# Selective scan: three bf16 parts of dt added by TensorE in three passes, and a sixteenth of x spread by TensorE

### What does this kernel compute?

```python
xz = x @ W_in
xp, z = jnp.split(xz, 2, axis=-1)
Bm, Cm = jnp.split(xp @ W_x, 2, axis=-1)
dt = jax.nn.softplus(xp @ W_dt + b_dt)
A = -jnp.exp(A_log)
def step(h, inp):
    x_t, dt_t, B_t, C_t = inp
    dA = jnp.exp(dt_t[..., None] * A)
    h = dA * h + (dt_t * x_t)[..., None] * B_t[:, None, :]
    y_t = jnp.einsum('bdn,bn->bd', h, C_t)
    return (h, y_t)
y = scan(step) + xp * D
y = y * jax.nn.silu(z)
return y @ W_out
```

### Which lines change?

The three parts of an element lie side by side in SBUF and DRAM (channel, part, token), so that a run in DRAM is 3 x 37 values where it was 37, and each of the two groups of partitions gets only its own 12 of each 24 channels, on 4 rows. TensorE adds the parts in three accumulating passes of two products of 444 columns, each with 4 rows of contraction, where one pass had products of 512 and 376 columns and 12 rows. The last half step of x of each image (444 of 7104 elements) is no longer in the broadcast load: four short rows are loaded and spread by TensorE with one float32 product per image into bank 7, and ScalarE copies it to `xs`. The sums of all images now share bank 6, with a wait on VectorE's taking of the image before. The 0/1 matrix is made in float32 with fewer instructions and copied to bf16.

```diff
-    bc_d = nc.dram_tensor("bc_rows", [B, ROWS, P, T], BF16).ap()
+    dt_d = nc.dram_tensor("dt_rows", [B, KI, P, 3, T], BF16).ap()
-        parts = sb("parts", [P, 3, KI, TOK], BF16)
+        parts = sb("parts", [P, KI, B, 3, T], BF16)
-                        act.copy(parts[:, 0, m, :], dt[:, m, :]).then_inc(s_hi, 1)
+                        act.copy(parts[:, m, :, 0, :], dt[:, m, :].rearrange("p (b t) -> p b t", t=T)).then_inc(s_hi, 1)
...
-        rows = sb3("rows_bc", [64, 2, P * T], BF16)
+        rows = sb3("rows_bc", [32 + KI, 2, C4, HG2, 3, T], BF16)
+        xr = sb3("x_short", [XR + KI, 2, HC])
...
-            return bank(2 * (n % 3), 2)[:, 0:COLS]
+            return bank(2 * (n % 3), 2)[:, BANK - HC:BANK + HC]
...
+            n = 2 * COLS - (HC if j == STEPS // 2 - 1 else 0)
+            src = x_d[b, 2 * u:2 * u + 2].rearrange("m p t -> (m p t)")[at:at + n]
+            eng.dma_start(xs[u * NS:(u + 1) * NS, 2 * j:2 * j + 2, :].rearrange("p s f -> p (s f)")[:, 0:n],
                           src.partition_broadcast(NS)).then_inc(s_x[j], 16)
...
+                    sp.dma_start(dt_d[b].rearrange("k p i t -> p k (i t)"),
+                                 parts[:, :, b, :, :].rearrange("p k i t -> p k (i t)")).then_inc(s_wr[b % 2], 16)
...
+                    src = dt_d[b].rearrange("k (c g f) i t -> g k c (f i t)", c=C4, g=2)
                     for g in range(2):
+                        sp.dma_start(rows[32 * g:32 * g + KI, b % 2, :, :, :, :].rearrange("k c f i t -> k c (f i t)"), src[g]).then_inc(s_rd[b % 2], 16)
+                    from_one(sp, s_px, b - 1)
+                    sp.dma_start(xr[XR:XR + KI, b % 2, :],
+                                 x_d[b, :, P - HG2:P, :].rearrange("m p t -> m (p t)")).then_inc(s_rd[b % 2], 16)
...
-                    for g, (x0, x1) in enumerate(((0, BANK), (BANK, COLS))):
-                        r = slice(32 * g, 32 * g + ROWS)
-                        mm = pe.matmul(decay_ps(n)[:, x0:x1], sel[r, c // (STEPS // 2), :],
-                                       rows[r, b % 2, at + x0:at + x1], start=True, stop=True)
+                    for i in range(3):
+                        for g in range(2):
+                            r = slice(32 * g, 32 * g + KI)
+                            mm = pe.matmul(decay_ps(n)[:, g * HC:(g + 1) * HC], sel_b[r, c // C4, :],
+                                           rows[r, b % 2, c % C4, :, i, :], start=(i == 0), stop=(i == 2))
                     mm.then_inc(s_pdt, 1)
+
+                def spread_x(b):
+                    pe.wait_ge(s_rd[b % 2], 48 * (b // 2 + 1))
+                    from_one(pe, s_xc, b)
+                    pe.matmul(bank(7)[:, 0:HC], sel[XR:XR + KI, 1, :], xr[XR:XR + KI, b % 2, :],
+                              start=True, stop=True).then_inc(s_px, 1)
...
+                        from_one(pe, s_yd, b)
...
+                    if c == 2:
+                        spread_x(b)
...
+                def copy_x(b):
+                    act.wait_ge(s_px, b + 1)
+                    from_one(act, s_sc, STEPS * b)
+                    act.copy(xs[:, STEPS - 1, HC:COLS], bank(7)[:, 0:HC]).then_inc(s_xc, 1)
...
+                    if c == 3:
+                        copy_x(b)
...
+                    if c == STEPS - 1:
+                        pool.wait_ge(s_xc, b + 1)
```

More of the change, by code:

```diff
@@ L389, in build_scan_block @@
     STEPS = DI // 2 // GRP
-    ROWS = 3 * KI
+    HG2 = GRP // 2
+    HC = HG2 * T
+    C4 = STEPS // 2
+    XR = 64
     CG, CT = 4, 10
@@ L397, in build_scan_block @@
         sb = sb_in(ctx)
-        sel = sb("sel", [128, 2, 128], BF16)
+        sel = sb("sel", [128, 2, 128])
+        sel_b = sb("sel_b", [128, 2, 128], BF16)
         a_neg = sb("a_neg", [128, 1])
@@ L425, in build_scan_block @@
             s_w = sem("scan_weights")
-            s_selz = sem("sel_zeroed")
             s_sel = sem("sel_set")
-            s_al = sem("a_log_loaded")
             s_ae = sem("a_exp")
@@ L457, in _ @@
                         sp.dma_start(a_neg[u * NS:(u + 1) * NS, :],
-                                     A["L0_attn_A_log"].rearrange("(n a) -> n a", a=1)).then_inc(s_al, 16)
+                                     A["L0_attn_A_log"].rearrange("(n a) -> n a", a=1)).then_inc(s_w, 16)
                     sp.dma_start(w_out[:, :, :], A["L0_attn_W_out"].rearrange("(k p) d -> p k d", p=P)).then_inc(s_wout, 16)
@@ L468, in _ @@
                     pool.memset(c_diag[:, :, :], 0.0).then_inc(s_cz, 1)
[L469 to L481, removed]
+                    pool.memset(sel[:, :, :], 0.0).then_inc(s_sel, 1)
+                    pool.wait_ge(s_sel, 1)
+                    for half in range(2):
+                        for q in range(3):
+                            sv = sel[32 * q:32 * q + KI, :, half * NS:(half + 1) * NS]
+                            pool.affine_select(out=sv, in_=sv, compare_op=ALU.not_equal, fill=1.0,
+                                               base=-2 * half, pattern=[[-1, 2], [0, NS]],
+                                               channel_multiplier=1).then_inc(s_sel, 1)
+                    pool.wait_ge(s_sel, 7)
+                    pool.tensor_copy(sel_b[:, :, :], sel[:, :, :]).then_inc(s_sel, 1)
                     for m in range(KI):
@@ L487, in _ @@
                         pool.wait_ge(s_hi, m + 1)
-                        pool.tensor_tensor(v[:, m, :], dt[:, m, :], parts[:, 0, m, :], ALU.subtract).then_inc(s_r1, 1)
+                        pool.tensor_tensor(v[:, m, :].rearrange("p (b t) -> p b t", t=T), dt[:, m, :].rearrange("p (b t) -> p b t", t=T), parts[:, m, :, 0, :], ALU.subtract).then_inc(s_r1, 1)
                 @block.tensor
@@ L492, in _ @@
                     layer_norm_pe(pe, L, h, sq, over[:, :], TOK)
-                    pe.wait_ge(s_w, 6 * 16)
+                    pe.wait_ge(s_w, 8 * 16)
                     def project(grp, lhs, rhs, kk, width):
@@ L525, in _ @@
                     layer_norm_act(act, L, xc, sq, eps, TOK)
-                    act.wait_ge(s_al, 32)
+                    act.wait_ge(s_w, 8 * 16)
                     act.activation(a_neg[:, :], a_neg[:, :], ACT.Exp).then_inc(s_ae, 1)
@@ L543, in first_parts @@
                         act.wait_ge(s_z0, m + 1)
-                        act.copy(parts[:, 0, m, :], dt[:, m, :]).then_inc(s_hi, 1)
+                        act.copy(parts[:, m, :, 0, :], dt[:, m, :].rearrange("p (b t) -> p b t", t=T)).then_inc(s_hi, 1)
                     def second_parts(m):
                         act.wait_ge(s_r1, m + 1)
-                        act.copy(parts[:, 1, m, :], v[:, m, :]).then_inc(s_mid, 1)
+                        act.copy(parts[:, m, :, 1, :], v[:, m, :].rearrange("p (b t) -> p b t", t=T)).then_inc(s_mid, 1)
                     first_parts(0)
@@ L596, in _ @@
                         dve.wait_ge(s_mid, m + 1)
-                        dve.tensor_tensor(parts[:, 2, m, :], v[:, m, :], parts[:, 1, m, :], ALU.subtract)
+                        dve.tensor_tensor(parts[:, m, :, 2, :], v[:, m, :].rearrange("p (b t) -> p b t", t=T), parts[:, m, :, 1, :], ALU.subtract)
         sb3 = sb_in(ctx)
-        rows = sb3("rows_bc", [64, 2, P * T], BF16)
+        rows = sb3("rows_bc", [32 + KI, 2, C4, HG2, 3, T], BF16)
+        xr = sb3("x_short", [XR + KI, 2, HC])
         hs = sb3("hs", [128, 2, GRP, T, STEPS])
@@ L614, in build_scan_block @@
         s_sc = sem("scanned")
+        s_px = sem("x_spread")
+        s_xc = sem("x_copied")
         s_y = sem("y_summed")
@@ L635, in load_half @@
             at = 2 * j * COLS
-            src = x_d[b, 2 * u:2 * u + 2].rearrange("m p t -> (m p t)")[at:at + 2 * COLS]
-            eng.dma_start(xs[u * NS:(u + 1) * NS, 2 * j:2 * j + 2, :].rearrange("p s f -> p (s f)"),
+            n = 2 * COLS - (HC if j == STEPS // 2 - 1 else 0)
+            src = x_d[b, 2 * u:2 * u + 2].rearrange("m p t -> (m p t)")[at:at + n]
+            eng.dma_start(xs[u * NS:(u + 1) * NS, 2 * j:2 * j + 2, :].rearrange("p s f -> p (s f)")[:, 0:n],
                           src.partition_broadcast(NS)).then_inc(s_x[j], 16)
@@ L643, in store @@
                 def store(b):
-                    sp.dma_start(bc_d[b].rearrange("r p t -> p r t"),
-                                 parts[:, :, :, b * T:(b + 1) * T].rearrange("p i k t -> p (i k) t")
-                                 ).then_inc(s_wr[b % 2], 16)
+                    sp.dma_start(dt_d[b].rearrange("k p i t -> p k (i t)"),
+                                 parts[:, :, b, :, :].rearrange("p k i t -> p k (i t)")).then_inc(s_wr[b % 2], 16)
                 def load(b):
+                    src = dt_d[b].rearrange("k (c g f) i t -> g k c (f i t)", c=C4, g=2)
                     for g in range(2):
-                        sp.dma_start(rows[32 * g:32 * g + ROWS, b % 2, :],
-                                     bc_d[b].rearrange("r p t -> r (p t)")).then_inc(s_rd[b % 2], 16)
```

(32 more changed lines are left out.)

### What does the profiler show before the change?

One profiled execution on the slowest core, in us unless ns is written; L12 is line 12 of the kernel. 1 busy time (PEld: TensorE's weight loads), 2 busy tenths in 40 slices (PEclk: granted clock), 3 DMA queues, 4 the chain that ended last, 5 costly groups with the idle time before them and its releaser, 6 DMA issues. The chain is left out here.

```text
span 819.4 us, 12039 instructions
## 1 busy us (share of the span) xinstructions
PE 600.3 (73%) x4691; PEld 426.2 (52%) x4691; DVE 502.8 (61%) x616; ACT 329.2 (40%) x475; POOL 423.5 (52%) x313
## 2 busy tenths in 40 slices
PE   2869803667555655765746899999997887769997
PEld 2536500222222221222435799999984665469996
DVE  5235827889998999999447765334112565365532
ACT  1221444445555455545164314443301335354450
POOL 0021427888989999999264505555405011036441
PEclk9959955555656677567867669999985999759997
DMA  4040379999999999998071012220002000032200
GB/s 119 1 92 0 41 132 190 218 223 221 222 235 233 236 239 246 237 231 194 0 205 37 1 54 82 85 80 0 1 1 30 0 2 2 24 99 68 72 12 22
DMA packets 60468, 85.77 MB, mean 105 GB/s; under 512 B 35448, under 2 KB 49316, under 8 KB 60420
## 3 DMA queue, kind: packets, MB, share of 16 engines
q1 hardware_dynamic: 59344, 84.43, 45.1%
q10 hardware_dynamic: 1076, 0.68, 0.3%
HBM read 82.36 MB, written 2.73 MB: 104 GB/s over the span
## 5 line engine op out<-in xcount | busy, mean ns | idle before, releaser
L808 DVE TENSOR_TENSOR_SCAN hs<-PS,xs 128x888 f32<-128x888 f32 x128 | 248.8, 1992 | 39.8 <-POOL xs L785 23.3
L785 POOL TENSOR_TENSOR xs<-xs,bb 128x888 f32<-128x888 f32 x128 | 242.2, 1919 | 42.8 <-DMA xs<-x_rows 42.7
L762 ACT ACTIVATE PS<-PS,a_neg 128x864 f32<-128x864 f32 x128 | 122.3, 956 | 139.8 <-PE PS L685 139.4
L1280 POOL TENSOR_TENSOR moe_hid_lo<-moe_hid,moe_hid_hi 128x592 fp32r<-128x592 f32 x72 | 109.3, 1544 | 122.0 <-ACT moe_hid_hi L1452 121.4
L685 PE MATMUL PS<-rows_bc,sel 12*128 12x512 bf16 (+1 forms) x256 | 68.2, 489 | 127.5 <-DVE hs L808 101.5
L685 PEld LDWEIGHTS PS<-rows_bc,sel 12*128 12x128 bf16 x256 | 13.2, 97 | 186.3 <-DVE hs L808 131.9
L1325 PE MATMUL PS<-moe_x_hi,moe_w_hi 128*128 128x296 f32 x288 | 89.9, 322 | 19.9 <-DVE moe_x_lo L1493 14.2
L1342 PE MATMUL PS<-moe_w_hi,moe_hid_hi 128*128 128x192 f32 (+1 forms) x360 | 101.4, 282 | 0.9 <-DVE moe_gT L1567 0.9
L1458 ACT ACTIVATE moe_hid<-PS,VB 128x592 f32<-128x592 f32 x72 | 54.3, 756 | 117.6 <-PE PS L1325 108.9
L1342 PE MATMUL PS<-moe_w_lo,moe_hid_hi 128*128 128x192 f32 (+1 forms) x360 | 101.3, 281 | 0.0
L1342 PE MATMUL PS<-moe_w_hi,moe_hid_lo 128*128 128x192 f32 (+1 forms) x360 | 101.1, 281 | 0.0
(11 more groups left out here) (242 smaller groups left out, 805.8 us busy)
## 6 DMA issues: line engine op xcount, KB each, us to landing
xs<-x_rows SPq DMA_DIRECT2D x128, 444.0 KB, 9.1
moe_w<-in_L_ffn_w SPq DMA_DIRECT2D x8, 576.0 KB, 5.6
moe_w<-in_L_ffn_w SPq DMA_DIRECT2D x8, 384.0 KB, 3.2
moe_w<-in_L_ffn_w SPq DMA_DIRECT2D x16, 192.0 KB, 4.1
rows_bc<-bc_rows SPq DMA_DIRECT2D x32, 83.2 KB
moe_w<-in_L_ffn_W SPq DMA_DIRECT2D x8, 288.0 KB, 3.0
img<-in_x SPq DMA_DIRECT2D x3, 576.0 KB, 6.8
moe_w<-in_L_ffn_W SPq DMA_DIRECT2D x8, 192.0 KB, 2.4
```

The lines of the kernel that those rows point to most:

```text
L762: act.activation(d, d, ACT.Exp, scale=a_neg[:, 0:1]).then_inc(s_da, 1)
L785: pool.tensor_tensor(x, x, bb[:, b % 2, :].unsqueeze(1).to_broadcast([128, GRP, T]), ALU.mult).then_inc(s_u, 1)
L808: dve.tensor_tensor_scan(hs[:, b % 2, :, :, c].rearrange("p f t -> p (f t)"), decay_ps(n), xs[:, c, :], 0.0, ALU.mult, ALU.add).then_inc(s ...
L1280: pool.tensor_tensor(hid_p[s][1][:, m, :], hid[(s * MC + m) % 3][:, :], hid_p[s][0][:, m, :].bitcast(F32), ALU.subtract).then_inc(s_hlo, 1)
```

### How long did it take before?

| what | value |
|---|---|
| median of 3 runs | 830.86 us (825.41 to 834.67) |
| the profiled execution's own time | 821.32 us |
| its span | 819.4 us |
| mean granted TensorE clock | 0.776 |
| the scan stage's first and last scan, start | 120.5 us, 394.2 us |
| in 100 to 400 us: DMA queue q1 | 62.53 MB, 31248 packets, 95.0% of 16 engines |
| packets under 512 B in 100 to 400 us | 22672 |
| one broadcast transfer of x (128 of them) | 444.0 KB, 9.1 us to landing |
| one store or one load of dt's parts (16 and 32 of them) | 83.2 KB |
| VectorE's idle time before the first scan, for ScalarE's first Exp | 15.87 us |
| first store of dt's parts issued, first spread started | 107.75 us, 118.91 us |

### What was expected?

It took VectorE's scans and x's broadcast load, almost level, as the bound. Some 18 us of waits and 2 to 3 at the start, less 3 to 4 exposed, were netted at about 17 to 19: 813 us, range 801 to 834.

### What happened to the run time?

The kernel now needs 2.9% more time.

The kernel after took 852.82 us (median of 4 runs, 851.99 to 853.80), the kernel before 828.23 us beside it: a ratio of 1.0286, 95% interval 1.0217 to 1.0355. It is slower by 24.6 us. The profiled execution had a span of 851.8 us. By the starts of the first and the last scan, the scan stage ran from 123.2 to 423.5 us, 300.3 us long, where it had run from 120.5 to 394.2 us, 273.7 us.

What follows compares the result with a forecast made beforehand.

Steps and rivals of the forecast that it cites:

- What bounds the stage before: Scan stage: VectorE's scans and GpSimd's multiplies, about 16 us per image, almost level with x's broadcast load, slower early on.
- The added work: TensorE: three passes per spread at 1.2 us (lower clock) or 0.7 us (higher); product for x up to 1.5 us per image.
- busier engines should hold the higher clock longer: TensorE's clock in the scan stage: the reason given for allowing only 3 to 4 us of exposed work in all.
- the exposed cost of 3 to 4 us in all: Scan stage, where spreads alternate with sums of 2.15 us: added TensorE work not hidden, 3 to 4 us in all.
- The strongest way to the other side: Clock stays low; TensorE gets 6 to 7 us more per image, bounds at 18 to 19; near 850 us; slower chance 0.14.
- The gain: Scan stage: with some 7 to 8% less DMA traffic, some 18 of VectorE's 23.3 us wait for GpSimd go.
- The sum: Whole kernel: gains of some 18 and 2 to 3 us less 3 to 4 us exposed, given as net about 17 to 19.
- The start: Before the first spread, where the first store and load of dt's parts stand: 2 to 3 us shorter.

### Why was the prediction wrong?

The main cause of the slowdown: with three passes of products that contract only 4 rows, TensorE did so much more work at its lower clock that it became the bound of the scan stage. It was busy 18.93 of 20 us at a granted clock of 0.50 (1.2 GHz), an image took 19.06 us where eight scans need 16, and VectorE waited 66.7 us for the decays (15.9 before). The waits stand in the burst of spreads and sums that follows an image's last scan; in the rest of the image TensorE itself waits for scans, 1.07 us. With the same passes contracting 64 rows, most of them zeros, the mean clock of the stage was 0.79 and the kernel took 817.2 us in place of 852.8. With one pass alone, the other two parts of dt left out, it took 819.8 us.

- **What bounds the stage before: right.** It was put down to VectorE's scans with the broadcast load of x just behind or ahead of them. In the steady stage VectorE waited 23.3 us for GpSimd and GpSimd 28.4 us for x.
- **The added work: the columns were sized right, the clock was not.** Three passes were put at 1.2 us at the lower clock and 0.7 us at the higher; they took 1.29 and 0.77 us. The step that failed is "busier engines should hold the higher clock longer", and with it the exposed cost of 3 to 4 us in all. The clock did the reverse: its mean fell from 0.62 to 0.50 while TensorE's busy time rose from 160.68 to 246.50 of 266 us. The exposed cost was 3.2 us per image, not per kernel: 46.9 us in all, which no saving of 23.3 us could pay for.
- **What the Trainium skill says of it.** The page "TensorE: Matmul & The Clock Gate" (section "What's actually happening") ties the gate to how busy the engine has been and puts a busy engine at the full clock. This case's trace does not agree: TensorE, busy 18.93 of 20 us, kept the lower level through the stage, and the same columns with more rows did not. The same page of the Trainium skill (section "Why this matters for your kernels") holds that one product of few rows takes as long as one of all rows; here the trace agrees, 1.29 us for a spread with 4 rows and with 64 at 0.50.
- **The strongest way to the other side: right in course and size.** The prediction's best case against itself was that the clock stays low, TensorE becomes the bound at 18 to 19 us per image and the kernel ends near 850 us; measured were 19.06 us and 852.8 us. It gave no reason for the clock to stay low, and a kernel slower by over 1% had a chance of 0.14.
- **The gain: too large.** Some 18 of the 23.3 us that VectorE waits for GpSimd were forecast to go. With one pass alone, where TensorE is no longer in the way, 16.4 us stayed, so 7 went. The lighter transfers of dt's parts did not count: with the passes contracting 64 rows and x loaded whole, the wait was 26.0 us. What was gained came from the sixteenth of x, about 1% of the time once the clock is up; at the lower clock, loading x whole again without the new product for it made the kernel 7.3 us faster. The sum had a slip as well: 18 and 2 to 3 less 3 to 4 are 16 to 18 us, not 17 to 19, which changes nothing here.
- **The start: no gain shown.** It was forecast 2 to 3 us shorter. The first store of dt's parts did come back sooner (its load was issued 2.6 us after it, before 4.0), but it was issued 1.7 us later, the first spread came 8.8 us after the load in place of 7.2, and the first scan began at 123.2 in place of 120.5 us. With the short load of x taken away the first scan stayed at 123.2 us, so that load is not the reason. With 64 rows and x loaded whole it began at 119.5 us, with 64 rows in the kernel before at 117.9. These are single executions; what delayed the start is left open.

What stays open is what held the clock low: in the form with 64 rows the second group of rows also moved to another partition, and this was not tried apart from the rows. A product at the same clock took the same time in both places. With one pass of 4 rows, both groups where they were, the mean clock was 0.55 with TensorE busy 189 of 266 us; the kernel before, with one pass of 12 rows in the same places, had 0.62 with 161. That points to the rows, but the product for x and the split of the columns differ as well.

### What carries over to other kernels?

Before adding products to TensorE, read the granted clock of the stage beside its busy share, and work out the stage with all of TensorE's work, old and new, at the lower level. If TensorE becomes the bound there, the forecast hangs on the clock, and a higher one should not be assumed: here the clock decided between 817 and 853 us. Products that contract 4 rows gave work without raising the clock. Padding the contraction to 64 rows with zeros, with a move of one group to another partition, cost no time per product and brought the clock up. A share of DMA traffic saved is not the same share of the wait saved: a seven per cent lighter queue took 7 of 23.3 us, and fewer short packets by themselves took none that shows.

### What did the runs show of the hardware?

TensorE was busy 18.93 of 20 us in every window from 160 to 420 us and was granted 0.50 of its clock in all of them; the products there contracted 4 rows in the spreads and 128 in the sums. From 312 to 326 us it had no gap at all, and the clock was 0.50. The same stage with 64 rows in the spreads, and one group of them on another partition, had a mean of 0.79 from 124 to 390 us, between 0.66 and 0.91 in windows of 20 us from 200 to 380 us. In the kernel before, with one pass and TensorE busy 161 and 156 of 266 us, going from 12 rows to 64 raised the mean only from 0.62 to 0.66.

The float32 product for x (4 rows, 444 columns, two instructions of 0.94 to 1.10 us) ran interleaved with the three passes of a spread on other rows: the stretch from the spread's start to the next sums took 1.79 us, where a spread alone took 1.22 us, both at a granted clock of 0.50.
